# Softmax attention: a new order of the steps of one unit on four engines

### Which function is being tuned?

```python
def _L1_xattn_ref(query_sequence, key_value_sequence, key_value_padding_mask, Wq, bq, Wkv, bkv, Wo, bo, apply_causal_mask):
    H, DQ, DV = (16, 64, 64)
    q = (query_sequence @ Wq + bq).reshape(b, tq, H, DQ)
    kv = key_value_sequence @ Wkv + bkv
    k = kv[..., :H * DK].reshape(b, tkv, H, DK)
    v = kv[..., H * DK:].reshape(b, tkv, H, DV)
    scores = jnp.einsum('bqhd,bkhd->bhqk', q, k) / jnp.sqrt(jnp.float32(DK))
    scores = jnp.where(key_value_padding_mask[:, None, None, :], neg_inf, scores)
    scores = jnp.where(causal[None, None, :, :], scores, neg_inf)
    attn = jax.nn.softmax(scores, axis=-1)
    out = jnp.einsum('bhqk,bkhd->bqhd', attn, v).reshape(b, tq, H * DV)
    return out @ Wo + bo
x = _layernorm(x + _L1_xattn_ref(x, ctx_1024, ...))
```

### Which lines change?

Four loops are put in another order; no instruction is added or removed. On VectorE an iteration now masks and takes the maxima of unit u+3 before it sums unit u+2, with the lower parts and the norm ahead of both. On GpSimd the subtraction of u+3 comes before the division of u+2, and the mask and the bias are built two steps apart. On ACT the exponential of u+2 comes behind the probability copy and the qT copy. `turn_xc` and its copies move from the end of the iteration before to a place right behind the transposition of the probabilities.

```diff
@@ -1313,15 +1313,15 @@
                 pool.wait_ge(w_rounded, k + 1)
                 pool.tensor_tensor(w_low[:, k, :], raw[k], w_high[:, k, :], ALU.subtract).then_inc(w_ready, 1)
             mask_of(0)
-            for u in range(-4, UNITS + 3):
+            for u in range(-4, UNITS + 4):
+                if 0 <= u + 3 < UNITS:
+                    below(u + 3)
                 if 0 <= u + 2 < UNITS:
                     normalise(u + 2)
-                if 0 <= u + 3 < UNITS:
-                    below(u + 3)
                 g, k = divmod(u, PER)
-                if k == 3 and 0 <= g < GROUPS:
+                if k == 5 and 0 <= g < GROUPS:
                     plus_bias(g)
-                if k == 4 and 0 <= g < GROUPS - 1:
+                if k == 3 and 0 <= g < GROUPS - 1:
                     mask_of(g + 1)
                 if k == 1 and g >= 1:
                     norm_scale(g - 1)
@@ -1385,21 +1385,21 @@
             for i in range(6):
                 qk_out(0, i)
             for u in range(-4, UNITS + 1):
-                if 0 <= u + 2 < UNITS:
-                    exponential(u + 2)
                 if 0 <= u < UNITS:
                     probT_out(u)
+                if u % PER in (0, 1) and 1 <= u // PER + 1 < GROUPS:
+                    xc_out(2 * (u // PER + 1) + u % PER)
                 items = qk_items(u)
                 for h, i in items[0:1]:
                     qk_out(h, i)
+                if 0 <= u + 2 < UNITS:
+                    exponential(u + 2)
                 for h, i in items[1:2]:
                     qk_out(h, i)
                 if 0 <= u < UNITS:
                     attT_out(u)
                 if u + 4 < UNITS:
                     v_out(u + 4)
-                if (u + 1) % PER in (0, 1) and 1 <= (u + 1) // PER + 1 < GROUPS:
-                    xc_out(2 * ((u + 1) // PER + 1) + (u + 1) % PER)
 
         @block.tensor
         def _(pe):
@@ -1506,6 +1506,8 @@
             for u in range(-4, UNITS + 1):
                 if 0 <= u < UNITS:
                     turn(u)
+                if u % PER in (0, 1) and 1 <= u // PER + 1 < GROUPS:
+                    turn_xc(2 * (u // PER + 1) + u % PER)
                 items = qk_items(u)
                 for h, i in items[0:1]:
                     qk_project(h, i)
@@ -1519,8 +1521,6 @@
                     values(u)
                 if u + 4 < UNITS:
                     v_project(u + 4)
-                if (u + 1) % PER in (0, 1) and 1 <= (u + 1) // PER + 1 < GROUPS:
-                    turn_xc(2 * ((u + 1) // PER + 1) + (u + 1) % PER)
 
         @block.vector
         def _(dve):
@@ -1585,19 +1585,19 @@
             xc_lower(1)
             dve.wait_ge(bias_ready, 1)
             dve.tensor_tensor(out_b[:], out_bank[:, 0:D], w["bo"][:], ALU.add).then_inc(bias_ready, 1)
-            for u in range(-4, UNITS + 3):
-                if 0 <= u + 2 < UNITS:
-                    sums(u + 2)
+            for u in range(-4, UNITS + 4):
+                g, k = divmod(u, PER)
+                if k in (0, 1) and 1 <= g + 1 < GROUPS:
+                    xc_lower(2 * (g + 1) + k)
+                if k == 1 and g >= 1:
+                    norm_stats(g - 1)
+                if k == 3 and g >= 1:
+                    norm(g - 1)
                 if 0 <= u + 3 < UNITS:
                     masked(u + 3)
                     tops(u + 3)
-                g, k = divmod(u, PER)
-                if k == 1 and g >= 1:
-                    norm_stats(g - 1)
-                if k == 2 and g >= 1:
-                    norm(g - 1)
-                if (u + 1) % PER in (0, 1) and 1 <= (u + 1) // PER + 1 < GROUPS:
-                    xc_lower(2 * ((u + 1) // PER + 1) + (u + 1) % PER)
+                if 0 <= u + 2 < UNITS:
+                    sums(u + 2)
                 if k == 0 and g >= 1:
                     residual(g - 1)
 
```

### What does the profiler show before the change?

One profiled execution on the slowest core, in us unless ns is written; L12 is line 12 of the kernel. 1 busy time (PEld: TensorE's weight loads), 2 busy tenths in 40 slices (PEclk: granted clock), 3 DMA queues, 4 the chain that ended last, 5 costly groups with the idle time before them and its releaser, 6 DMA issues. The chain is left out here.

```text
span 1808.6 us, 23504 instructions
## 1 busy us (share of the span) xinstructions
PE 1285.7 (71%) x7642; PEld 997.1 (55%) x7643; DVE 1106.1 (61%) x2510; ACT 751.6 (42%) x1276; POOL 647.2 (36%) x556
## 2 busy tenths in 40 slices
PE   3435536545609933776767999999999799889897
PEld 1224536445506621543555777777777676667675
DVE  3655876777303335666662566566665489898976
ACT  4453010010102213455444666666666455545454
POOL 0000241222260043000003555566556436556575
PEclk9667667677559976667766999999999889999999
DMA  8200000000211113000000000000000023334231
GB/s 206 77 0 0 1 0 0 0 0 0 59 63 39 38 46 94 0 0 0 0 0 1 1 2 1 1 1 1 1 1 1 1 85 111 105 96 131 90 125 63
DMA packets 70240, 65.33 MB, mean 36 GB/s; under 512 B 16480, under 2 KB 49162, under 8 KB 70026
## 3 DMA queue, kind: packets, MB, share of 16 engines
q1 hardware_dynamic: 60810, 57.02, 10.9%
q0 software_dynamic: 2048, 4.20, 0.8%
q10 hardware_dynamic: 7296, 3.02, 0.7%
HBM read 54.38 MB, written 9.83 MB: 36 GB/s over the span
## 5 line engine op out<-in xcount | busy, mean ns | idle before, releaser
L1721 POOL TENSOR_TENSOR t_hidden_part<-t_hidden,t_hidden_part 128x512 fp32r<-128x512 f32 x136 | 188.9, 1397 | 133.8 <-ACT t_hidden_part L1771 133.7
L2020 DVE TENSOR_TENSOR t_hidden<-t_hidden,t_combine 128x512 f32<-128x512 f32 x128 | 161.6, 1263 | 4.1
L1771 ACT ACTIVATE t_hidden_part<-t_hidden 128x512 fp32r<-128x512 f32 x136 | 85.7, 630 | 92.2 <-DVE t_hidden L2020 92.1
L2013 DVE TENSOR_TENSOR t_hidden<-t_act_gate,t_bank 128x512 f32<-128x512 f32 x136 | 92.2, 678 | 40.1 <-ACT t_act_gate L1791 23.2
L1841 PE MATMUL t_bank<-t_xT_high,t_wT_high 128*128 128x512 f32 x272 | 110.9, 408 | 5.4 <-DVE t_hidden L2013 5.0
L1841 PE MATMUL t_bank<-t_xT_low,t_wT_high 128*128 128x512 f32 x272 | 107.9, 397 | 0.0
L1841 PE MATMUL t_bank<-t_xT_high,t_wT_low 128*128 128x512 f32 x272 | 107.6, 395 | 0.0
L1791 ACT ACTIVATE t_act_gate<-t_bank 128x512 f32<-128x512 f32 x136 | 80.3, 590 | 51.4 <-PE t_bank L1841 51.2
L1841 PE MATMUL t_bank<-t_hidden_part,t_wT_high 128*128 128x512 f32 x272 | 89.2, 410 | 13.0 <-POOL t_hidden_part L1721 12.3
L1285 POOL TENSOR_TENSOR L_xattn_Wkv<-L_xattn_Wkv,sa_rsum 128x960 f32<-128x960 f32 x32 | 57.3, 1791 | 75.3 <-DVE sa_rsum L1558 75.3
L530 PE MATMUL la_bank<-L_xattn_dense_w,la_spread 128*128 128x128 f32 x512 | 67.4, 301 | 17.7 <-DVE la_spread L601 17.7
(11 more groups left out here) (406 smaller groups left out, 3508.0 us busy)
## 6 DMA issues: line engine op xcount, KB each, us to landing
t_combine<-weights_of SPq DMA_DIRECT2D x256, 128.0 KB, 2.9
sorted_x<-t_zeros SPq DMA_DIRECT2D x1, 2496.0 KB, 10.3
X<-in_x SPq DMA_DIRECT2D x4, 512.0 KB, 7.7
L_ffn_fc<-in_L_ffn_expert_fc SPq DMA_DIRECT2D x1, 2048.0 KB
L_ffn_proj<-in_L_ffn_expert_proj SPq DMA_DIRECT2D x1, 2048.0 KB
out<-X SPq DMA_DIRECT2D x8, 256.0 KB, 2.3
ctx<-in_ctx SPq DMA_DIRECT2D x1, 1920.0 KB, 16.2
t_x_in<-sorted_x SPq DMA_DIRECT2D x3, 448.0 KB, 3.8
```

The lines of the kernel that those rows point to most:

```text
L1721: pool.tensor_tensor(parts[1][u % 4][:], hidden[u % 3][:], parts[0][u % 4][:], ALU.subtract).then_inc(hidden_ready, 1)
L1771: act.activation(parts[0][u % 4][:], hidden[u % 3][:], ACT.Copy).then_inc(high_ready, 1)
L2013: dve.tensor_tensor(hidden[u % 3][:], act_gate[u % 2][:], up_bank[u % 2][:], ALU.mult).then_inc(product_ready, 1)
L2020: dve.tensor_tensor(hidden[u % 3][:], hidden[u % 3][:], combine[n % AHEAD1][:], ALU.mult).then_inc(weighed, 1)
```

### What were the times without the change?

| what | before |
| --- | --- |
| time, median of 3 runs | 1807.43 us (1805.63 to 1808.3) |
| profiled execution, its own time / span | 1810.34 us / 1808.6 us |
| attention stage in the span | 947 to 1439 us |
| busy in 1000:1400 of the span, in 50 us slices: PE | 45.90 to 47.21 us |
| the same: DVE, ACT, POOL | 26.24 to 31.51, 31.43 to 32.21, 28.85 to 30.78 us |
| granted clock of TensorE, 1000:1400 | 1.00 |
| masking, maxima, sums (L1545, L1550, L1556), each | 1.15 us |
| subtraction, division (L1281, L1285), each | 1.79 us |
| exponential (L1362), copy of turned probabilities (L1368) | 1.00, 1.01 us |
| copy of the turned context (L1340), its lower part (L1535) | 0.57, 0.66 us |

### What was predicted before the run?

The prediction took a ring through VectorE, GpSimd and ACT to bind the attention unit, with TensorE just behind. From 1807.4 us it took 16 (loop, net) and 8 (tail), giving about 1783 us, range 1774 to 1793.

### Faster or slower?

Run time went down by 1.8%.

The changed kernel takes 1775.62 us (median of 4 runs, 1774.74 to 1775.92) against 1807.81 us in the same session: 32.2 us less, ratio 0.9824 with a 95% interval of 0.9812 to 0.9836. The forecast was 1783 us in a range of 1774 to 1793.

What follows compares the result with a forecast made beforehand.

Steps and rivals of the forecast that it cites:

- the tail: Last seven units, without projections: the ring held them to 6.6 us where TensorE needs 4.3 to 5.2; gain 7 to 8 us.
- a ring of sum, mask, maxima, subtraction and exponential: Steady attention units: this chain through VectorE, GpSimd and ACT binds the unit, two sums starting 6.64 us apart; TensorE needs 6.4.
- ACT's order: Attention loop: the kT projection waits for the qT copy, which stands behind exponential and probability copy, 15.8 us in all.
- 29.2 us of TensorE's waits: Attention loop, 400 us window: four waits of TensorE, 15.8 + 4.0 + 4.7 + 4.7 us, counted as gain.
- 13 us as given back: Loop: seven times a group's first query projection waits for copies after the context's turn, a loss of 7 x 1.9 us.
- net 16: Attention loop: gain of about 16 us left from 29.2 us of waits after 13 us given back.
- The forecast wait of 1.9 us in each group: A group's first query projection: copies need some 2.5 us with latencies, of which the transposes cover 0.6; seven times.
- the two waits for the value copy: Attention loop: turning the inputs behind the probabilities removes these two TensorE waits, 4.7 us each in the 400 us window.
- The way to the other side: GpSimd's division late for the turns: 21 us lost against net 16, no tail gain, about 1812 us; chance of slower 0.03.

### Why was the prediction right, and where it was not?

The direction was right, and the time lay in the forecast range: 1783 us was forecast, 1775.6 us measured. In part that is luck: in the loop (from the first copied probabilities to those of unit 56) two errors cancelled, in the tail behind it the gain was forecast too large, and the gain of the fill ahead of it was not forecast at all.

**What held the loop.** The prediction said that a ring of sum, mask, maxima, subtraction and exponential bound the unit at 6.6 us, with TensorE just behind, and that opening it was the gain. That step failed. With the exponential's move alone, which leaves the ring closed, the sums stayed about 6.6 us apart and TensorE's plain units came every 6.30 us, because eight units with the group's extra work take 54.0 us on TensorE and the ring only about 8 x 6.6 = 52.8. Opening the ring as well, with the inputs turned in the old place, shortened the loop by only 1.1 us more, from 377.0 to 375.9. What bound the loop was ACT's order, which the prediction had named too, but only as what TensorE meets just behind the ring. ACT took the exponential first, which waited for GpSimd's subtraction, and the probability copy and the qT copy stood behind it; TensorE's projection of the keys (kT) waited for the copied queries (qT) in 49 of 64 cases before, 24.1 us in the stage, and in 4 cases and 3.2 us after. The view of the qT copy's line names who waited for it (us in total, times), before and then after:

```profile
  PE sa_bank L1422: 24.1, 49
...
  PE sa_bank L1422: 3.2, 4
```

**The main cause of the 32.2 us** is two changes of about equal weight. The move of the exponential behind the qT copy alone brings the kernel from 1808.8 to 1789.3 us; it shortens the loop by 18.6 us. The new order of sums, subtractions and divisions alone, with its places for mask, bias and norm, brings it to 1789.1 us; it works at the ends, 5.7 us in the fill and 5.5 in the tail, and 4.8 in the loop. Both together, with the inputs turned in the old place, give 1773.9 us. Without the exponential's move the whole change takes 1817.5 us, 42 us more than with it and slower than the kernel before; but most of that is the new place of the turning, which costs 23.8 us in the loop when the exponential stands in front.

**The waits in sum.** The prediction took 29.2 us of TensorE's waits as the loop's gain and 13 us as given back by turning the next group's inputs right behind the probabilities, net 16; the loop gained 15.2 us. The match hides two errors. The forecast wait of 1.9 us in each group came as 1.85 us. Not forecast was that the granted clock would drop behind it, in four of seven groups, at 10.5 - 8.9 = 1.6 us each, 6.3 us together. Against that the other units gained more than their waits add up to: without the drop a group of eight units takes 53.6 us, before 56.7, a gain of 3.1 us where 2.3 were counted, 5.4 us over seven groups. Where those 0.8 us a group sit was not settled.

**The new place of the turning** was counted as a loss against the two waits for the value copy that it removes. Right in sign, for another reason: with the old place and all else changed, the loop took 375.9 us instead of 380.4, and the kernel 1773.9 us (1771.1 to 1776.9), which the timing can't tell from 1775.6. The 4.5 us are less than the 6.3 us of the clock's drop; a group without the drop took 53.6 us with the new place and 54.0 with the old.

**The fill** was left out, and this was the largest miss in size: 8.1 us. In the first iterations before, ACT stood at an exponential whose subtraction wasn't done, a qT that was ready to be copied lay behind it, and TensorE waited 2.3 and 2.8 us. Timeline of the kernel before:

```profile
981.24 0.70 PE L1422 MATMUL sa_bank<-sa_cT,sa_w_high 128*128 128x480 f32 x2 [2.31 <-ACT sa_qT L1348]
...
987.81 1.17 PE L1422 MATMUL sa_bank<-sa_cT,sa_w_high 128*128 128x480 f32 x2 [2.84 <-ACT sa_qT L1348]
```

The second one runs at the lower clock, 1.17 us for what takes 0.70. The granted clock stayed at 0.50 for six us before; in the changed kernel it was 1.00 at the same distance from the stage's start (40 to 46 us), and from 973.4 to 1000 us throughout:

```profile
987.50:993.50 6.00, 4.91 (x16) 3.88 (x17) 3.59 (x5) 2.45 (x5) 3.58 (x2) 0.50 0.00 0
981.40:987.40 6.00, 5.02 (x50) 3.81 (x47) 4.27 (x5) 4.97 (x8) 4.74 (x4) 1.00 0.01 3
```

From the longer durations that is an estimated 2 to 3 of the 8.1 us. The exponential's move alone gave 4.1 us of the fill, the new order of sums and subtractions alone 5.7 us.

**The tail** was forecast at 7 to 8 us and gave 5.3. The mechanism was right: there the ring does bind, since TensorE has no projections of queries and keys, and the move of the exponential alone left the tail at 52.4 us, while the new order of sums and subtractions alone brought it to 44.3. VectorE's half of that order is not enough: with the division ahead of the subtraction again a ring of 6.07 us through the division held the tail at 50.7 us and the kernel took 1788.9 us. The term that was missed is VectorE's norm of 3 us ahead of a late masking, after which a turn waited 2.07 us for the division; with these 2.07 us the gain would be about 7.4. Moved behind the sum, it delayed the last masking instead, and the tail took 47.0 us.

**The way to the other side**, divisions that come late for the turns, didn't occur in the loop: no turn of probabilities waited there. Of the 32.2 us about 28.6 are seen in the stage. The rest is no larger than the scatter of the stage's start (941.4 to 947.5 us in eight kernels with the same work ahead of it, the early ones those with the higher granted clock in 525:550), and no run ties it to the change.

### What carries over to other kernels?

- A ring through several engines that is a little longer than a plain unit need not bind: compare it with the mean over a whole group, longer iterations included, and look whether the buffers can carry the lag. It does bind where the slowest engine's work shrinks, as in the tail.
- On an engine that copies for TensorE, first ask which copy is needed soonest. An instruction that waits for another engine, with a unit of slack of its own, belongs behind the copies that have none.
- A step put directly ahead of its user makes that user wait for every copy in between, and what is put ahead of that copy counts in full: the same turning, placed right behind the turned probabilities, cost 4.5 us in the loop with the exponential behind the copies and 414.6 - 390.8 = 23.8 us with it in front.

### What did the runs show of the hardware?

- A wait of 1.85 us between dense stretches was enough for a drop of TensorE's granted clock in four of seven cases, and in one of six in the kernel with the division first; behind waits of 3.25 us it dropped in all seven, while the waits of 0.57 and 0.78 us of the kernels with the old turning left it at 1.00 throughout 1000:1350. In the windows view the drop reads 0.57 for 1097:1101, with eight Wo matmuls in 1.91 us instead of 1.05. The Trainium skill, page "TensorE: Matmul & The Clock Gate", section "What's actually happening", gives two states of the clock, 1.2 and 2.4 GHz; by that page the mean of 0.57 is time at the lower level with a little of the upper, and the doubled durations agree.
- VectorE's norm, four tensor_scalar instructions of 128x128, took 1.11 us where GpSimd was idle (the last group, after 1403.6), 2.58 to 3.08 us beside a division or subtraction of GpSimd in the kernels before and after, and 4.04 us in the one with the division first, beside a division and the subtraction right behind it, while GpSimd's 1.79 us grew to 1.83 at most. In the kernels before and after, a single one of these instructions took 0.34 us in the median and 1.83 us at most. The Trainium skill, page "SBUF — State Buffer", section "Who interferes with whom", says that a tensor_scalar can run in a mode that takes a pair of ports shared with GpSimd, and that the one of the two that comes second is then blocked until the first is done; the trace agrees, 1.83 us being about one GpSimd instruction of 1.79 us.
